# Two cross attentions of a decoder: a later turn of the scores, and scores kept between two softmaxes

### What is the reference?

```python
qk = jnp.einsum('bhqd,bhkd->bhqk', Q, K)
scores = qk / math.sqrt(dk)
mean_sim = scores.mean(axis=(-2, -1))
max_sim = scores.max(axis=-1).mean(axis=-1)
probs = jax.nn.softmax(scores, axis=-1)
entropy_proxy = jnp.var(probs, axis=-1, ddof=1).mean(axis=-1)
feats = jnp.stack([mean_sim, max_sim, entropy_proxy], axis=-1)
hidden = jax.nn.gelu(_linear(feats, w1, b1), approximate=False)
hidden = jax.nn.gelu(_linear(hidden, w2, b2), approximate=False)
log_t = jnp.clip(_linear(hidden, w3, b3), LOG_T_MIN, LOG_T_MAX)
t = jnp.exp(log_t)[..., None]
attn_scores = qk / (2.0 * t)
attn = jax.nn.softmax(attn_scores, axis=-1)
out = jnp.einsum('bhqk,bhkd->bhqd', attn, V)
out = out.transpose(0, 2, 1, 3).reshape(b, sq, d)
return _linear(out, Wo, bo)
```

### What does the change do?

In the second layer the turns follow the scores by three steps (four `less` tiles in place of three), the next batch's rows and queries are made in the first two steps of a batch in place of the last two, and the weighted values, the reciprocals, the output projection and the addition are each placed in a later step; the projection writes into the bank of the key sums. The third layer no longer uses the loop. `L2_scores` goes the way of the second layer: the lessened scores are turned, ScalarE reads each turned tile twice, once for the exponential and once to copy it into `kept` (128 x 8 x 8 x 256 floats), GpSimd squares the exponentials, TensorE sums both over the keys with matmuls of 256 columns, and turns the sums back, so that VectorE makes the ratios on 128 x 32 values for each batch. `L2_weighted` begins at `kept`: one exponential for each two heads with the temperature as the scale, then sums, weighted values, projection and addition.

```diff
-class CrossLane:
...
-            with v.Fori(0, B // LANES) as i:
-                in_turn(*(ln.vector(v, i) for ln in lanes))
-    st.close()
...
-            v.tensor_scalar(g["factor"][:, :, :].rearrange("p b h -> p (b h)"), lt[:, :], 0.5, None, ALU.mult)\
+            v.tensor_scalar(g["factor"][:, :, :].rearrange("p b h -> p (b h)"), lt[:, :], 0.5 * (D // H) ** 0.5, None, ALU.mult)\
...
+def L2_scores(nc, g, wts, kept):
...
+    HI, NI, SR = 8, 4, 3
+    N, C = B * NI, H // 2
...
+    scores = [st.ps(f"s{i}") for i in range(SR)]
+    across = [st.ps(f"t{i}") for i in range(2)]
+    mixed = st.ps("mixed")
+    totals, back = st.ps("u"), st.ps("back")
...
+    less = [st.sb(f"less{i}", [128, HI, SC]) for i in range(4)]
+    e = [st.sb(f"e{i}", [128, C, S]) for i in range(2)]
+    sq = [st.sb(f"sq{i}", [128, C, S]) for i in range(2)]
...
+            for s in STEPS:
+                b, i = divmod(s, NI)
...
+                j = s - 4
+                if 0 <= j < N:
+                    bj, ij = divmod(j, NI)
+                    t, hh = divmod(ij, 2)
+                    pool.wait_ge(exped, j + 1)
+                    if bj >= 2:
+                        pool.wait_ge(counted_sq, bj - 1)
+                    part_of = (slice(None), slice(4 * hh, 4 * hh + 4), slice(t * 128, t * 128 + 128))
+                    pool.tensor_tensor(sq[bj % 2][part_of], e[bj % 2][part_of], e[bj % 2][part_of], ALU.mult)\
+                        .then_inc(squared, 1)
...
+            def count(of, b, at):
+                for m in range(4):
+                    for gr in range(2):
+                        mm = pe.matmul(totals[32 * m:32 * m + 32, at:at + S], w("ones")[:, 32 * gr:32 * gr + 32],
+                                       of[b % 2][:, 4 * gr + m, :], start=(gr == 0), stop=(gr == 1),
+                                       tile_position=(0, 32 * m))
+                return mm
...
+            for s in STEPS:
+                b, i = divmod(s, NI)
...
+                    if s >= SR:
+                        pe.wait_ge(lessened, s - SR + 1)
+                    pe.matmul(scores[s % SR][:, :], q_sb[b % 2][:, t * 128:t * 128 + 128],
+                              kbd[b % 2][:, hh * HI:hh * HI + HI, :], start=True, stop=True).then_inc(scored, 1)
...
+                j = s - 3
+                if 0 <= j < N:
+                    pe.wait_ge(lessened, j + 1)
+                    if j >= 2:
+                        pe.wait_ge(t_freed, j - 1)
+                    for m in range(4):
+                        mm = pe.transpose(across[j % 2][:, m * 128:m * 128 + 128], less[j % 4][:, 2 * m:2 * m + 2, :],
+                                          ident[:, :])
+                    mm.then_inc(turned, 1)
+                if i == 0 and b + 1 < B:
+                    turn_rows(b + 1)
+                if i == 0 and 2 <= b < B + 2:
+                    pe.wait_ge(squared, NI * (b - 1))
+                    count(sq, b - 2, S).then_inc(counted_sq, 1)
+                if i == 0 and b >= 3:
+                    p = b - 3
+                    pe.wait_ge(rows_done, p + 1)
+                    pe.wait_ge(x_freed, mean(p))
+                    pe.wait_ge(topped, NI * p + NI)
+                    n = 0
+                    for f in range(3):
+                        for t in range(QT):
+                            of = row[p % 5][:, f, t * H:t * H + H] if f < 2 else \
+                                ratio[p % 2][:, t, :].rearrange("p (m g i) -> p g m i", m=4, g=2)
+                            mm = pe.matmul(back[0:64, 0:H], w1s[:, f * 64:f * 64 + 64], of,
+                                           start=(n == 0), stop=(n == 3 * QT - 1))
+                            n += 1
+                    mm.then_inc(hid_filled, 1)
+                if i == 1 and b + 1 < B:
+                    queries(b + 1)
+                if i == 2 and b + 1 < B:
+                    mean_rows(b + 1)
+                if i == 2 and 2 <= b < B + 2:
+                    p = b - 2
+                    pe.wait_ge(su_done, p + 1)
+                    if p >= 1:
+                        pe.wait_ge(hid_freed, p)
+                    for n in range(4):
+                        mm = pe.transpose(back[:, n * 128:n * 128 + 128], su[:, n * 128:n * 128 + 128], ident[:, :])
+                    mm.then_inc(su_back, 1)
+                if i == 3 and 1 <= b <= B:
+                    p = b - 1
+                    pe.wait_ge(exped, NI * b)
+                    if p >= 1:
+                        pe.wait_ge(su_done, p)
+                    count(e, p, 0).then_inc(counted, 1)
...
+            for s in STEPS:
+                b, i = divmod(s, NI)
+                j = s - 3
+                if 0 <= j < N:
...
+                    act.wait_ge(turned, j + 1)
+                    if bj >= 2:
+                        act.wait_ge(counted, bj - 1)
+                        act.wait_ge(squared, NI * (bj - 1))
+                    view = across[j % 2][:, :].rearrange("p (m q) -> p m q", m=4)
+                    part_of = (slice(4 * hh, 4 * hh + 4), slice(t * 128, t * 128 + 128))
+                    act.activation(e[bj % 2][:, part_of[0], part_of[1]], view, ACT.Exp).then_inc(exped, 1)
+                    act.activation(kept[:, bj, part_of[0], part_of[1]], view, ACT.Copy).then_inc(t_freed, 1)
+                if i == 0 and b + 1 < B:
...
+                    queries(b + 1)
+                if i == 1 and 2 <= b < B + 2:
+                    p = b - 2
+                    act.wait_ge(counted, p + 1)
+                    act.wait_ge(counted_sq, p + 1)
+                    if p >= 1:
+                        act.wait_ge(su_back, p)
+                    act.activation(su[:, :], totals[:, :], ACT.Copy).then_inc(su_done, 1)
+                if i == 2 and b + 1 < B:
...
+            for f, n in enumerate((SC * S, S, (SC - 1) * S)):
+                v.tensor_scalar(w1s[:, f * 64:f * 64 + 64], w("w1")[:, f * 64:f * 64 + 64], 1.0 / n, None, ALU.mult)\
+                    .then_inc(w1s_done, 1)
+            sums = back[:, :].rearrange("p (k t h e) -> p k t h e", k=2, t=QT, e=D // H)[:, :, :, :, 0]
+            for s in STEPS:
+                b, i = divmod(s, NI)
...
+                late = i == 3 and 0 <= p < B
+                if late:
+                    v.wait_ge(su_back, p + 1)
+                    v.reciprocal(rec[:, :, :], sums[:, 0]).then_inc(rec_done, 1)
...
+                if i == 1 and b + 2 < B:
+                    nrm[b % 2].take_moments(v, (b + 2) // 2)
+                if i == 3 and b + 2 < B:
...
+                    v.tensor_scalar(ratio[p % 2][:, :, :], part[:, :, :], -1.0 / SC, None, ALU.add)\
+                        .then_inc(rows_done, 1)
+    st.close()
...
+def L2_weighted(nc, g, wts, kept):
...
+            pe.wait_ge(loaded, 16)
+            value_rows(0)
+            for b in range(B):
+                if b + 1 < B:
+                    value_rows(b + 1)
+                pe.wait_ge(v_done, 2 * b + 2)
+                if b >= 2:
+                    pe.wait_ge(ot_done, b - 1)
+                for left, bank, signal in ((w("ones"), sums[b % 2], counted), (vbd[b % 2], product[b % 2], weighed)):
+                    for gr in range(2):
+                        for m in range(4):
+                            if signal is counted:
+                                pe.wait_ge(exped, C * b + 4 * gr + m + 1)
+                            at = 32 * gr if signal is counted else 128 * gr + 32 * m
+                            mm = pe.matmul(bank[32 * m:32 * m + 32, 0:S], left[:, at:at + 32],
+                                           PT[b % 2][:, 4 * gr + m, :], start=(gr == 0), stop=(gr == 1),
+                                           tile_position=(0, 32 * m))
+                    mm.then_inc(signal, 1)
+                if b >= 1:
+                    projected(b - 1)
+            projected(B - 1)
+        @block.scalar
+        def _(act):
+            act.wait_ge(heat_done, 2)
+            for b in range(B):
+                if b >= 2:
+                    act.wait_ge(weighed, b - 1)
+                for c in range(C):
+                    act.activation(PT[b % 2][:, c, :], kept[:, b, c, :], ACT.Exp, scale=heat[:, b, c:c + 1])\
+                        .then_inc(exped, 1)
...
 def L2_xattn(nc, g, wts):
-    with nc.sbuf_tensor("hidden", [64, B, H], F32) as hidden, nc.sbuf_tensor("factor", [128, B, H], F32) as factor:
+    with nc.sbuf_tensor("hidden", [64, B, H], F32) as hidden, nc.sbuf_tensor("factor", [128, B, H], F32) as factor, \
+            nc.sbuf_tensor("kept", [128, B, H // 2, S], F32) as kept:
         g["hidden"], g["factor"] = hidden, factor
-        looped_attention(nc, g, "l2xs", wts, "stats")
+        L2_scores(nc, g, wts, kept)
         temperature(nc, g, wts)
-        looped_attention(nc, g, "l2x", wts, "tempered")
+        L2_weighted(nc, g, wts, kept)
...
+                j = s - 3
                 if 0 <= j < N:
                     pe.wait_ge(lessened, j + 1)
```

(205 more changed lines are left out.)

506 lines of the change are left out of this document (154 added, 352 removed).

### What did one profiled run look like?

The page is one execution under the profiler, slowest core; times in us unless marked ns, Lnnn a source line. Parts: engine busy times, 40 slices in busy tenths (PEclk is TensorE's granted clock), DMA queues, the critical chain, the costliest instruction groups (busy, mean ns, idle before and its releaser), DMA issues. The chain is left out here.

```text
span 2454.3 us, 41006 instructions
## 1 busy us (share of the span) xinstructions
PE 1961.5 (80%) x12802; PEld 1324.4 (54%) x12806; DVE 1621.3 (66%) x4306; ACT 1046.4 (43%) x2639; POOL 952.1 (39%) x1406
## 2 busy tenths in 40 slices
PE   5997579999488636999996558667799799999955
PEld 2554358888384324666664234444466456656544
DVE  5774757777597787576576878777676364645550
ACT  2664445555242223553564344323144364454521
POOL 3550246665403103454454421112465252533434
PEclk9998679999799857999997679889799899999977
DMA  1002401111400000000000000000000000000042
GB/s 38 1 2 117 185 28 21 21 20 15 154 1 1 1 0 1 1 0 0 0 1 1 0 0 0 1 0 0 2 2 2 5 1 1 0 0 0 0 130 74
DMA packets 34630, 50.69 MB, mean 21 GB/s; under 512 B 3289, under 2 KB 29017, under 8 KB 33856
## 3 DMA queue, kind: packets, MB, share of 16 engines
q1 hardware_dynamic: 26352, 40.73, 4.8%
q0 software_dynamic: 8144, 8.27, 1.9%
HBM read 39.00 MB, written 10.06 MB: 20 GB/s over the span
## 5 line engine op out<-in xcount | busy, mean ns | idle before, releaser
L3227 ACT ACTIVATE l3x_lane_p<-l3x_lane_s,l3x_lane_nmax 128x192 f32<-128x192 f32 (+1 forms) x256 | 119.1, 473 | 112.1 <-DVE l3x_lane_nmax L3285 112.1
L337 POOL TENSOR_TENSOR l2a_lane_p<-l2a_lane_p,l2a_lane_weight 128x512 f32<-128x512 f32 (+1 forms) x128 | 106.0, 828 | 108.1 <-DVE l2a_lane_weight L673 105.0
L3074 POOL TENSOR_TENSOR l3x_lane_pc<-l3x_lane_p,l3x_lane_rec 128x128 f32<-128x128 f32 x128 | 51.2, 400 | 244.0 <-DVE l3x_lane_rec L3292 242.7
L573 ACT ACTIVATE l2a_lane_p<-l2a_lane_r,l2a_lane_nmax 128x128 f32<-128x128 f32 (+1 forms) x256 | 106.0, 429 | 43.1 <-DVE l2a_lane_nmax L661 43.0
L435 PE MATMUL l2a_lane_r<-l2a_lane_kbd,l2a_lane_q 128*128 128x256 f32 (+1 forms) x256 | 107.4, 505 | 0.0
L3075 POOL TENSOR_TENSOR l3x_lane_p<-l3x_lane_p,l3x_lane_rec 128x512 f32<-128x512 f32 (+1 forms) x128 | 105.8, 827 | 0.0
L1153 DVE TENSOR_REDUCE l0a_nmax<-l0a_first 128x2 f32<-128x512 f32 x128 | 82.4, 687 | 33.0 <-PE l0a_first L943 30.9
L3285 DVE TENSOR_REDUCE l3x_lane_nmax<-l3x_lane_s 128x2 f32<-128x640 f32 (+1 forms) x128 | 87.8, 687 | 24.1 <-PE l3x_lane_s L3138 23.5
L3134 PE MATMUL l3x_lane_s<-l3x_lane_k,l3x_lane_q 64*128 64x320 f32 (+1 forms) x512 | 89.9, 428 | 10.9 <-ACT l3x_lane_p L3227 8.9
L393 PE MATMUL l2a_lane_r<-l2a_lane_xnT,L_attn_weights 128*128 128x256 f32 x384 | 91.8, 394 | 0.0
L943 PE MATMUL l0a_first<-l0a_km,l0a_q 32*128 32x512 f32 x256 | 89.2, 689 | 0.8 <-DVE l0a_nmax L1153 0.8
(11 more groups left out here) (820 smaller groups left out, 5903.7 us busy)
## 6 DMA issues: line engine op xcount, KB each, us to landing
L_ffn_weights<-L_ffn SPq DMA_DIRECT2D x1, 13435.0 KB, 36.1
l3f_w<-L_ffn_W SPq DMA_DIRECT2D x16, 256.0 KB, 5.9
L_attn_weights<-L_attn SPq DMA_DIRECT2D x1, 2449.0 KB, 11.2
L_xattn_weights<-L_xattn SPq DMA_DIRECT2D x1, 2114.0 KB, 18.6
L_ffn_weights<-L_ffn SPq DMA_DIRECT2D x16, 128.0 KB, 3.7
l0f_rows<-l0f_act SPq DMA_DIRECT2D x1, 1056.0 KB, 6.7
l0f_rowv<-L_ffn SPq DMA_DIRECT2D x1, 1024.0 KB, 4.7
l0f_acc<-sb_x SPq DMA_DIRECT2D x1, 1024.0 KB, 5.2
```

Of the source, the lines that this page charges most:

```text
L337: pool.tensor_tensor(P[:, :, 0:n], P[:, :, 0:n], by[:, i % self.PR, :].unsqueeze(2).to_broadcast([128, 2, n]), ALU.mult).then_inc(self.p_d ...
L573: e = act.activation(self.P[m][:, hh, 0:n], R.bank(k)[:, hh * S:hh * S + n], ACT.Exp, bias=self.nmax[:, m, hh:hh + 1], accum_out=self.sums ...
L3227: e = act.activation(self.P[m][:, hh, :, :].rearrange("p t k -> p (t k)")[:, 0:n], self.scores[:, hh * 512:hh * 512 + n], ACT.Exp, bias=se ...
```

### What were the times without the change?

| what | value |
|---|---|
| median of 3 runs | 2467.85 us (2467.55 to 2472.88) |
| profiled execution, its own time | 2456.21 us |
| span from first to last instruction | 2454.3 us |
| mean granted TensorE clock | 0.894 |
| TensorE matmul busy | 1961.5 us, 80% of the span |
| VectorE busy | 1621.3 us, 66% |
| ScalarE busy | 1046.4 us, 43% |
| GpSimd busy | 952.1 us, 39% |

### Did it help?

Change in run time: -4.4%.

| what | before | changed |
|---|---|---|
| median of 4 runs | 2469.57 us (2467.55 to 2472.88) | 2356.33 us (2353.69 to 2360.36) |
| ratio, 95% interval | | 0.9558 (0.9536 to 0.958) |
| profiled execution, its own time | 2456.21 us | 2355.59 us |
| span | 2454.3 us | 2353.7 us |
| second layer's stage | 103.6 us | 92.7 us |

The change made the kernel 4.4% faster, 113.2 us by the medians. A stage's length is counted here from its first instruction to the first of the next stage, in the two profiled executions; for the statistics stage the end is the first activation of the temperature's stage. The three stages together fell by 10.9 + 27.3 + 74.7 = 112.9 us, close to the difference of the medians.

A forecast was written before the change was run, and what follows sets the result against it. Stages run behind barriers; TensorE nearly bounds the second layer and would limit the new statistics stage, ScalarE the tempered one. Savings of 7 + 32 + 61 = 100 us give 2368 us, range 2346 to 2392 us.

The forecast's parts named there:

- Stages follow one another behind barriers, so what each saves comes off the end.: Whole kernel: savings of second layer, statistics and tempered stages add up, 7 + 32 + 61 = 100 us.
- Tempered stage: Third layer's second softmax: only 64 exponentials left on ScalarE, 30 us, plus fill and tail; 43 us, 61 less.
- fill and tail: Tempered stage: time around ScalarE's 64 exponentials, about 13 us together.
- Statistics stage: Third layer's first softmax: key reductions leave VectorE, TensorE becomes the limit at about 85 us; 99 us, 32 less.
- The strongest way to no gain: New statistics stage locked into a chain between engines of well over 200 us; kernel ends at about 2475 us.
- Second layer: Second layer's stage, nearly TensorE-bound: no work goes away, waits within 17.8 us without a matmul shrink by about 7; 99 us.
- three steps of distance and earlier queries: Second layer's stage: turns three steps behind scores and queries made earlier should close about 7 us of TensorE's waits.
- A half clock in the light tempered stage: Tempered stage: smaller risk that a half clock puts about 10 us on it, by estimate.
- contention between GpSimd and VectorE: Smaller risk that GpSimd and VectorE hinder each other; no stage or size given.

### Why was the prediction right in direction, and where its terms were off?

The main cause: the third layer's second softmax begins at scores that the first one left in memory, so norm, queries, scores, maxima, subtractions and turns are made once. The tempered stage fell from 106.7 to 32.0 us, 74.7 of the 113 us that the kernel gained. When that stage was made to compute its scores again, in the same new order as the second layer's, it took 88.9 us and the kernel 2414 us; so 56.9 us are the kept scores themselves and 17.8 us the order without the loop.

**"Stages follow one another behind barriers, so what each saves comes off the end."** Right: the savings of the three stages, 10.9 + 27.3 + 74.7 us, add up to 112.9 us, and the medians differ by 113.2 (2469.57 to 2356.33). That the two agree so closely is chance, as executions of one kernel differ by 5 us and more. The time of 2356 us lies inside the stated 2346 to 2392 us; the forecast of 100 us saved, or 2368 us, was 13 us short: the tempered stage gave 13.7 us more than forecast and the second layer's 3.9 more, the statistics stage 4.7 less.

**Tempered stage, forecast 43 us and 61 saved; measured 32.0 us and 74.7 saved: the mis-sized term.** That ScalarE would set the pace was right: its 64 exponentials ran from start to end without a gap, while TensorE's weight loads waited for them 15 times, 3.6 us in all. It was right by little, as TensorE's matmuls covered nearly all of that time too (25.5 of 25.7 us), and the busy times of the stage point the other way: TensorE's cover 29.1 of the 32.0 us, ScalarE's exponentials 25.6 and VectorE 24.2. Two sizes were off. The larger is the fill and tail, forecast at 13 us and measured at 32.0 - 25.6 = 6.4 us: the first exponential starts 1.1 us after the stage does, and after the last one there remain a reciprocal of 1.76 us, a product, a projection and an addition. The other is the exponentials, forecast at 0.47 us each, 30 us, from the duration of an activation that stood alone. One lasts 493 ns here, but back to back they follow each other every 0.40 us (25.6 us for 64). The Trainium skill, "ScalarE: Activation LUTs", section "What ACT_TABLE_LOAD costs", gives for an activation with immediate operands 186 ns and 0.833 ns for each element of a row, about 93 ns more for an operand that is a pointer, as the scale is here, and an overlap of about 93 ns between neighbours. For 256 elements that is an estimate of 492 ns, and of 399 ns from start to start, and the trace agrees with both. The last 2.7 us of the difference lie in the old length: it was taken as 104 us from a window that began 2.5 us into the stage, which took 106.7.

**Statistics stage, forecast 99 us and 32 saved; measured 101.1 us and 27.3 saved.** The new length was close, and its cause as foretold: TensorE is busy for 86.4 us where about 85 were forecast. Of the 4.7 us missing, 2.1 lie in the new length and 2.6 in the old one: the 131 us were a window that began 3.7 us ahead of the stage's first instruction, while the stage took 128.4. With 64 VectorE reductions put back whose results nobody reads, ahead of the normed rows that TensorE waits for, the stage took 128.9 us again; with the same ones at the end of each step, behind those rows, 118.5 us. So the relief of VectorE is worth 17 to 28 us, by where the work would stand, and neither run filled VectorE (104 us of 127.7 and 103 of 117.4). How much the new order would save with the reductions in their best place stays open.

**The strongest way to no gain, a chain between ScalarE's double reading, GpSimd's squares and TensorE's in-order waits.** It did not come: in the 99.6 us window of the statistics ScalarE was busy for 47.2 us and GpSimd for 54.0, and TensorE waited 2.4 us in all for ScalarE's copy of the sums and 1.1 us for the ratios.

**Second layer, forecast 99 us and 7 saved; measured 92.7 us and 10.9 saved. Half of the reason was wrong.** The forecast took TensorE's work as unchanged and gave the gain to "three steps of distance and earlier queries". With the turns two steps behind again, as before, and the rest of the new order kept, the stage took 92.2 us, so the distance gave nothing there: before the change TensorE had waited for lessened scores once, for 0.9 us. What closed is the wait of the scores for the queries (5.0 us before, 0.7 after), of the projection for the weighted values (3.6 to 1.5) and of the turned rows for the bank that the values share (1.3 to none). In all, TensorE's time without a matmul fell by 7.2 us (15.4 to 8.2), about the 7 that were forecast. Its busy time, with the same count of matmuls, fell as well, by 3.7 us (88.2 to 84.5), and this the forecast lacked; no run tells its cause. In the statistics stage, whose turned tiles ScalarE reads twice, the turns two steps behind made 107.1 us of 101.1 in the one execution profiled, so there the distance was worth 6.0 us.

**A half clock in the light tempered stage, forecast as a small risk.** It did not come: the granted clock was 0.93 there, with 29.1 of 32.0 us covered by matmuls. The other small risk, contention between GpSimd and VectorE, did come, in the statistics stage, and cost little; the last section has it.

### What carries over to other kernels?

When two passes share their scores, look first at what the second pass repeats: keeping the scores was worth 57 us of a stage of 89. Its cost, a second read of each turned tile, was 19.2 us of ScalarE's time; ScalarE was busy for only 47.2 us of that stage's 99.6, and no matmul is recorded waiting for the copy, but no run left the copy out. A sum over keys that sit on the partitions can move to TensorE as a matmul with ones (8.7 us for all tiles here, against 21.6 us on VectorE, and 5.2 us more to turn two such sums back), which pays where VectorE is what holds the stage up. Size a stream of equal activations by its pace in a run of neighbours and not by the duration of a single one, and count a stage from its own first instruction.

### What did the runs show of the hardware that was not expected?

VectorE's normed rows, 128x128 from memory to memory, took 335 to 347 ns each in the old statistics stage, where no GpSimd instruction larger than 128x2 ran beside them. In the new stage they took up to 1117 ns with a median of 1044:

```profile
L195 DVE TENSOR_SCALAR l2xs_lane_xn<-sb_x,l2xs_lane_mv,l2xs_lane_rstd x16: 334/1044/1117, 1311.3 to 1377.6; 128x128 f32<-128x128 f32 x16
```

The columns after the count are the shortest, median and longest duration in ns. Nine of the sixteen took over 1 us, and each of these ended 0.08 to 0.09 us after a GpSimd instruction of 128x512 that ran beside it had ended, most often one that lays out the next batch's keys. Two normed rows, and the GpSimd instructions around them (start, duration in us):

```profile
1354.79 1.37 DVE L195 TENSOR_SCALAR l2xs_lane_xn<-sb_x,l2xs_lane_mv,l2xs_lane_rstd 128x128 f32<-128x128 f32 x2
1353.78 1.04 POOL L1475 TENSOR_TENSOR l2xs_sq<-l2xs_e 128x512 f32<-128x512 f32 x1 [1.10 <-ACT l2xs_e L1621]
1354.78 1.04 POOL L1452 TENSOR_TENSOR l2xs_kbd<-l2xs_kT,L_xattn_weights 128x512 f32<-128x512 f32 x1
```

The Trainium skill, "SBUF — State Buffer", section "SBUF: two separate sides", says that a VectorE instruction in a mode that uses two ports, or with two inputs from SBUF beside a GpSimd instruction that reads SBUF, shares a pair of memory ports with GpSimd as an exclusive lock: the one that starts first has the pair for its whole length, and the other is blocked. The trace agrees, as the long normed rows end with the GpSimd instruction beside them; the mode of the normed rows is not shown by it. It cost little: TensorE waited 5.0 us for normed rows in the whole stage, against 1.9 us in the old one. The reductions of 128x512 that were put back on VectorE kept their 674 ns beside the same GpSimd work.

The first stage of the program, which the change doesn't touch, is where the profiled executions differed. Its first two windows in the kernel before and then in the changed one:

```profile
0.00:61.00 61.00, 33.40 (x94) 17.08 (x94) 34.95 (x87) 13.97 (x27) 20.19 (x39) 1.00 0.14 38
61.00:122.00 61.00, 57.38 (x552) 32.77 (x556) 45.93 (x97) 41.67 (x81) 34.47 (x51) 1.00 0.01 1
```

```profile
0.00:61.00 61.00, 32.34 (x79) 16.46 (x80) 33.37 (x84) 12.80 (x24) 20.15 (x39) 0.78 0.14 38
61.00:122.00 61.00, 58.73 (x493) 33.22 (x493) 40.50 (x87) 36.27 (x71) 33.12 (x49) 0.86 0.00 1
```

The granted clock was 1.00 in one and 0.78 and then 0.86 in the other, and the stage behind it, the first layer's cross attention, began at 231.2 and at 238.2 us. It is not the change's doing, as in another execution of the changed kernel it began at 230.0 us. A difference of profiled spans below some 10 us is therefore read from the stages.
